# Split queries and keys of a self-attention stored once per part, and loaded into their stacks in pieces

### What does this kernel compute?

```
x = x + softmax(q0 k0^T / 4) v0                    # queries from x, keys and values from the context
xn = layernorm(x);  q, k, v = split(xn @ sa_in_w.T + sa_in_b)
x = x + (softmax(q k^T / 4) v) @ sa_out_w.T + b    # self-attention, 1024 x 1024 scores per head and batch
x = x + cross_attention(layernorm(x), context)
x = x + gelu(layernorm(x) @ w1.T + b1) @ w2.T + b2
```

### What was edited?

`q_rows` and `k_rows` get 32 rows for each head (high and low once each) in place of 48, and each chunk is stored with two transfers. The stack's 48 rows are loaded with two transfers for each tile and side: the 32 rows of both parts, and the 16 rows of the high part once more. For the queries the 32 rows lie at row 0 and the high part again at row 32; for the keys the high part is at row 0 and the 32 rows at row 16. What stands in the stacks is the same as before. The semaphore of a stack counts ten transfers where it counted six.

```
-    q_rows = nc.dram_tensor("q_rows", [BATCH * HEADS, HROWS, SEQ], FP32).ap()
-    k_rows = nc.dram_tensor("k_rows", [BATCH * HEADS, HROWS, SEQ], FP32).ap()
+    q_rows = nc.dram_tensor("q_rows", [BATCH * HEADS, HPARTS * HD, SEQ], FP32).ap()
+    k_rows = nc.dram_tensor("k_rows", [BATCH * HEADS, HPARTS * HD, SEQ], FP32).ap()
...
-        BANDED = {"proj_q1": Q_BANDS, "proj_k1": K_BANDS}
+        BANDED = {"proj_q1": range(HPARTS), "proj_k1": range(HPARTS)}
...
-                    for band, part in enumerate(BANDED[stage]):
-                        sp.dma_start(dst[:, band * HD:(band + 1) * HD, :], parts32[:, n % SB, part, :].bitcast(FP32)) \
+                    for part in BANDED[stage]:
+                        sp.dma_start(dst[:, part * HD:(part + 1) * HD, :], parts32[:, n % SB, part, :].bitcast(FP32)) \
                           .then_inc(parts_stored[n % SB], 16)
...
-                        sp.dma_start(Qst[n][low:low + HROWS, :, :].bitcast(FP32), q_rows[heads]
-                                     .rearrange("(n s) r t -> s r n t", s=2)[side]).then_inc(stack_in[att.name][n], 16)
-                        sp.dma_start(Kst[n][low:low + HROWS, :, :].bitcast(FP32), k_rows[heads]
-                                     .rearrange("(n s) r t -> s r n t", s=2)[side]).then_inc(stack_in[att.name][n], 16)
+                        both, high = slice(0, HPARTS * HD), slice(0, HD)
+                        for tile, src, at in ((Qst[n], q_rows, (0, HPARTS * HD)), (Kst[n], k_rows, (HD, 0))):
+                            for rows, first in zip((both, high), at):
+                                sp.dma_start(tile[low + first:low + first + rows.stop, :, :].bitcast(FP32),
+                                             src[heads, rows].rearrange("(n s) r t -> s r n t", s=2)[side]) \
+                                  .then_inc(stack_in[att.name][n], 16)
...
-                                   16 * (6 if att.whole else len(BANDS)) * (g // att.buffers + 1))
+                                   16 * (10 if att.whole else len(BANDS)) * (g // att.buffers + 1))
```

### What does the profiler show before the change?

How to read it: one execution, slowest core, us unless ns; L and a number is a source line. 1 busy time by engine, 2 the same in 40 slices (tenths; PEclk the granted TensorE clock), 3 DMA queues, 4 the chain that set the end, 5 groups by cost and what they waited for, 6 DMA issues and landing times.

```text
span 814.1 us, 13571 instructions
## 1 busy us (share of the span) xinstructions
PE 730.4 (90%) x5200; PEld 358.8 (44%) x5200; DVE 532.9 (65%) x851; ACT 441.7 (54%) x802; POOL 154.4 (19%) x341
## 2 busy tenths in 40 slices
PE   7568798388799999999999999997979997999998
PEld 3334444235233333333443433332444564556767
DVE  3546863697599999999889998870478775230001
ACT  4346453021488888888667766675645644323120
POOL 7344330341000000000001103141043223030000
PEclk9779899698899999999999999998999998999999
DMA  8967615535905040312205010016254700000001
GB/s 275 187 158 150 140 64 203 126 123 200 150 11 80 4 72 12 59 25 42 41 2 81 1 25 2 21 39 99 41 144 87 145 11 2 1 6 20 26 14 39
DMA packets 40751, 59.54 MB, mean 73 GB/s; under 512 B 8560, under 2 KB 23664, under 8 KB 40688
## 3 DMA queue, kind: packets, MB, share of 16 engines
q1 hardware_dynamic: 40400, 58.61, 32.1%
q10 hardware_dynamic: 288, 0.08, 0.0%
HBM read 36.31 MB, written 21.44 MB: 71 GB/s over the span
## 4 chain that ended last, share of the span: by engine, by line
PE 56%; DVE 20%; DMA 11%; SPq 4%; ACT 3%; issue 3%; POOL 2%; DVEq 0%; POOLq 0%; ACTq 0%
PE PV L829 14%; DVE nm L1060 13%; PE ST L813 11%; PE ST L721 5%; PE ST L717 5%; PE SM L756 5%; PE SM L708 3%; DMA stacks<-k_rows 3%; PE SM L698 2%; SPq L554 2%; DMA V<-mrow 2%; PE PV L721 2%; PE PV L717 2%; PE SM L702 2%; PE SM L778 2%
## 5 line engine op out<-in xcount | busy, mean ns | idle before, releaser
L947 ACT ACTIVATE prob<-ST 128x512 f32<-128x512 f32 (+1 forms) x640 | 349.7, 596 | 169.0 <-PE ST L813 160.1
L1060 DVE TENSOR_REDUCE nm<-SM 128x2 f32<-128x1024 f32 x256 | 308.8, 1221 | 24.1 <-PE SM L756 22.5
L829 PE MATMUL PV<-prob,Vst 128*32 128x256 f32 (+1 forms) x2304 | 205.0, 428 | 6.3 <-ACT prob L947 3.3
L813 PE MATMUL ST<-stacks 64*128 64x512 f32 (+1 forms) x608 | 172.0, 486 | 4.4 <-DMA stacks<-mrow 2.0
L756 PE MATMUL SM<-stacks 64*128 64x512 f32 x512 | 111.1, 429 | 25.6 <-DMA stacks<-k_rows 16.6
L813 PEld LDWEIGHTS ST<-stacks 64*128 64x128 f32 (+1 forms) x608 | 62.1, 174 | 140.0 <-ACT prob L947 102.6
L1063 DVE TENSOR_REDUCE nm<-SM 128x4 f32<-128x308 f32 x128 | 57.9, 471 | 48.5 <-PE SM L761 47.4
L829 PEld LDWEIGHTS PV<-prob,Vst 128*32 128x32 f32 x2304 | 46.3, 109 | 96.9 <-issue 70.4
L756 PEld LDWEIGHTS SM<-stacks 64*128 64x128 f32 x512 | 50.0, 190 | 47.9 <-issue 23.5
L1015 DVE TENSOR_TENSOR X<-ST,X 128x256 f32<-128x256 f32 x18 | 7.5, 422 | 90.5 <-PE ST L721 73.7
L936 ACT ACTIVATE pvT<-PV 128x512 f32<-128x512 f32 x48 | 28.7, 599 | 32.7 <-PE PV L829 32.6
(11 more groups left out here) (114 smaller groups left out, 703.0 us busy)
## 6 DMA issues: line engine op xcount, KB each, us to landing
stacks<-q_parts SPq DMA_DIRECT2D x72, 128.0 KB, 4.8
q_parts<-split SPq DMA_DIRECT2D x16, 384.0 KB
q_rows<-parts SPq DMA_DIRECT2D x24, 256.0 KB
k_rows<-parts SPq DMA_DIRECT2D x24, 256.0 KB
stacks<-q_rows SPq DMA_DIRECT2D x16, 384.0 KB
stacks<-k_rows SPq DMA_DIRECT2D x16, 384.0 KB
V<-q_parts SPq DMA_DIRECT2D x24, 128.0 KB, 4.7
fm<-in_xT SPq DMA_DIRECT2D x4, 512.0 KB, 7.9
```

The costliest lines, as they stand in the source:

```text
L813: mm(ST[0:att.keys, n % 3, :], keys_of(att, g, h, kt), QST[att.name][g % att.buffers][rows, at, j * BLK:(j + 1) * BLK], start=True, stop=T ...
L829: last = mm(PV[h * 32:(h + 1) * 32, queries], Vst[:, g % 2, kt, h, :], prob[:, t % 2, h, queries], start=(kt == 0 and first == 0), stop=(k ...
L947: act_fn(prob[0:att.keys, t % 2, h, :], ST[0:att.keys, n % 3, :], ACT.Exp, scale=SCALE if att.whole else 1.0).then_inc(exp_done, 1)
L1060: ins = vec.tensor_reduce(nm2[:, q % 2, c, tile, 2 * n:2 * n + 2], ps.rearrange("p (s k) -> p s k", s=2), AX.X, ALU.max, negate=True)
```

### What were the times without the change?

| | |
|---|---|
| median of 3 runs | 814.62 us (814.15 to 816.78) |
| profiled execution | 815.85 us, span 814.1 us |
| mean granted TensorE clock | 0.952 |
| busy: TensorE, VectorE, ScalarE, GpSimd | 90%, 65%, 54%, 19% of the span |
| DMA | 59.54 MB in 40751 packets |
| HBM read, written | 36.31 MB, 21.44 MB |

### What did the forecast say?

TensorE and VectorE set most of the end; the change aims at TensorE's two waits for stacks, 16.6 us together. −7.0 + 0.5 − 7.1 = −13.6 us from the 814.62 median gives 801.0 us, range 797 to 808.

### Faster or slower?

Faster: a run takes 1.2% less time than it did.

| | before | changed |
|---|---|---|
| median, first comparison | 815.70 us (4 runs) | 806.99 us (805.98 to 808.31, 4 runs) |
| ratio | | 0.9884, 95% interval 0.9855 to 0.9913 |
| profiled execution | 815.85 us, span 814.1 | 805.98 us, span 804.2 |

The change makes the kernel 1.2 to 1.4% faster, some 9 to 11 us in the medians, where 13.6 were forecast.

A forecast was written before the change was run, and what follows sets the result against it.

The forecast's parts named there:

- Term 1: First sequence's stores: with fewer queued ahead, stack 0's first load instruction is issued at 137.0 for 144.0, 7.0 us earlier.
- 12 stand for 18: First sequence's stores issued from 121.48 on fall from 18 to 12, saving 6 × 1.26 = 7.6 us before stack 0.
- Term 2: Stack loads in pieces of 32 and 16 rows: transfer slightly slower than with 48-row loads, +0.5 us.
- bounds (−2 to +1.6): Stack load in pieces: −2 if they even out the tail, +1.6 if all bytes go at 137 GB/s.
- The tail: End of stack 0's load, where DMA share falls over some 3 us; smaller pieces may even it out, −2 us.
- Term 3: Second sequence's stores: no backlog, so TensorE's wait for stack 1 (4.44 us) and slow pace behind it (2.7) go, 7.1 us.
- The slack: Stack 1 in attention 1: landing at 210.3, before TensorE wants it at 212.9, 2.6 us to spare.
- rival A: TensorE's wait for stack 1 stays in part: −9 us, or −6.5 (808.1) if none of it goes; chance 0.20.
- B: Stack loads get better without their tail: −15 to −16 us in all (800 to 799); chance 0.15.
- C: Stores into rows 128 KB apart slow from 1.26 to 1.9 us, so no change, 814.6 us; chance 0.04.
- D: Each extra stack piece costs like a whole load, about 2.5 us: +5.6, 820.2 us; chance 0.06 with like losses.

The follow-up runs named there:

- e3: The changed kernel with 48-row arrays again and a third store a chunk, into rows nothing reads, for the first sequence alone; 814.24 us.
- e4: The changed kernel with 48-row arrays again and a third store a chunk, into rows nothing reads, for the second sequence alone; 812.66 us.
- e10: The changed kernel with a stack's 48 rows loaded in three pieces of 16 rows, 14 instructions a stack for 10; 807.93 us, run once.
- e1: The kernel before with stacks loaded in pieces of 32 and 16 rows, 48-row arrays and three stores kept; 821.47 us for 818.03, ratio 1.0055.
- e8: The changed kernel measured again, unedited, against the kernel before; ratio 0.9862.
- e7: The changed kernel with DRAM rows ordered feature outside, part inside, and the eighth chunk stored after stack 0's loads; 804.78 us, 0.9839 of before.
- e9: The kernel before with stacks loaded in pieces of 32 and 16 rows and the eighth chunk's three stores after stack 0's loads; 822.34 us, run once.
- e11: The kernel before, three stores and whole loads kept, with DRAM rows ordered feature, part and the eighth chunk stored after stack 0's loads; 803.23 us, 0.9828.
- e5: The changed kernel with DRAM rows ordered feature outside, part inside, so a store's 128 rows lie at one pitch; 802.91 us, 0.9797 of before.

### Why was the prediction right in kind and too high in size?

**The forecast** was 801.0 us in a range of 797 to 808; measured 806.99, inside, near the upper end. Faster it is.

**Term 1, 7.0 us, measured 5.8.** The step that is off counts "12 stand for 18" and takes SyncE's wait to be for the last store. Stack 0 takes four of the first eight heads; the last chunk with these is the seventh, not the eighth. In the chain of the changed kernel the wait hangs on the second of the last four stores, as before on the third of the last six, issued at 137.88:

```profile
131.79 6.36 DMA k_rows<-parts
...
138.17 0.73 SPq L584
```

So 10 stand for 15, which is 5 x 1.26 = 6.3. Less 0.3 for a longer landing (6.36 for 6.08) and 0.2 for a sequence that began later (121.65 for 121.48), that is what was seen. ScalarE no longer waits for store buffers, as forecast (its longest wait in that stretch is 1.79 us, for TensorE), and VectorE's earlier work ends at 147.73, well covered.

**Term 2, +0.5, measured +1.3** (14.3 for 13.0 us); over the profiles of the changed kernel's form about +1.0. The sign and the bounds (−2 to +1.6) were right. The tail did get shorter, as hoped: in the changed kernel the share falls from 9 tenths to none within 1 us, where it takes some 3 in the earlier trace rows. But that brought nothing, for the nearly full engines just before it, from 146.3 to 149.3 us, moved only 115 to 139 GB/s. DMA of the changed kernel, 137.3 to 157.3 us in 40 slices:

```profile
DMA  5555488997979997999999899520000000000000
GB/s 213 205 197 205 160 179 251 287 213 74 147 90 180 197 180 93 202 197 123 115 123 123 123 139 98 66 25 16 16 0 0 0 0 0 0 0 0 0 0 0
```

The mis-sized term is the rate in pieces, of which the forecast took a third of the possible loss.

**Term 3, 7.1, measured 7.2.** From attention 1's start to the transposed rows it is 18.45 us before and 11.25 after. e3 and e4 show that it is the second sequence's backlog alone and that the slow half-steps count. One part was off: stack 1 starts at 192.84, not 189. The sequence's first store was issued 3.9 us earlier than before (163.98 for 167.91), where 6.5 were forecast, and c_parts' two stores took 2.45 us, where 1.2 were reckoned with; the copies took the 2.7 that were forecast. The slack bore it, though there was less room than forecast: 15.5 us from stack 1's first instruction to TensorE's need, where 17.1 were reckoned with. e10 shows that a load of 16.7 us is too long for it.

**Sum.** −5.8 + 1.3 − 7.2 = −11.7, and the rows show −11.6 at that point. Nothing later in attention 1 gave any of it back: the last c_parts keys of A2 are loaded 11.4 us earlier (469.15 for 480.59). In A2 the span loses 1.7 us. From the row copy before A2's seventh stack to the one after its eighth, the profile before needs 23.8 us (627.02 to 650.78), the changed one 26.0 (615.85 to 641.82); but e1, which is slower than before, needs 26.0 too, e3 25.7, and e8 26.3, where I had thought the loss might be gone. Over all fourteen profiles it is 23.8 to 28.1, and e7 and e9 are as short as the one before (24.0 and 24.2). I take this for variation from one execution to the next, in which the profile before was at the short end; its cause is open.

Against the profiled execution the forecast was 802.2, and 805.98 was measured: of the 3.7 us, 1.9 are terms 1 to 3 and 1.7 are A2. Taking the median of 814.62 as a base put the forecast 1.2 us lower still. So the mechanism was right, term 1 counted one chunk too many, and term 2 was too small. The forecast proper, 12 to 15 us less, was missed. The time lies inside the range only because that had room for rival A, which did not happen; this part is luck.

**Rivals.** A did not happen in the changed kernel; with 14 instructions a stack it began to (e10, 1.24 us). B: the loads got worse. C is excluded by e4, and by the stores' 1.26 us in the changed kernel. D is excluded by every load: four extra pieces cost 1 us together, 4.1 at most (e1), and not 10. By the prediction's own sum D turns the gain into a loss at 7.2 us a stack, not at 8.6; nothing hangs on it.

### What carries over to other kernels?

A transfer that nothing waits for can still set the time, by what it queues in front of: here 16 of 48 stores were removed, and the gain came from two loads behind them. Before counting the transfers in front of a wait, find the one whose landing releases it. And look at the DMA share while a transfer runs alone: 0.53 was the hint that each store could be made wide. Wide stores with none dropped, and the eighth chunk stored later, gave 15 us (e11), where the change gave 11 on the same chip (e12). When profiles of two kernels are compared, count from the last event before the edited stretch.

### What did the hardware show that I had not expected?

- A store of 128 partitions into 8 blocks of 16 rows ran at a share of 0.53 and 201 GB/s, the same 256 KB into 128 rows at one pitch at 0.88 and 331 GB/s.
- 1.6 MB loaded into 48 + 48 partitions took 13.2 us from the first instruction in whole transfers, 14.2 in pieces of 32 and 16 rows (13.6 to 14.6, and 13.0 once in e5), 14.6 in pieces of 16; in pieces behind a third queued store 17, and 14.2 with that store issued later.
- After 4.44 us of idleness TensorE ran three half-steps of 2.1 us, and 1.22 us each before and after it (6.4 us for 3.7), with a granted clock of 0.50 from 218 to 221 us. Slow half-steps also followed 3.89 (e4), 4.31 (e9) and 2.80 us (e1, a mean clock of 0.67 in the next 5 us); after 1.24 us (e10) and without idle time there were none.
